# The first states come as diagonals from the host, and the factor e moves into an exponential

## What was changed

The diagonals become an input that the host lays out, of the first state itself. The builds on GpSimd, their stores and the waits for both are gone. The outer exponential gets a bias of 1.0, which is the factor e, and VectorE multiplies by the first state itself. The unscaled diagonals are read in a2 as before.

```diff
--- before.py
+++ after.py
@@ -40,7 +40,7 @@
 C_BL1, C_BL2, C_BF1, C_BF2, C_AB1, C_A, C_ST = 706, 707, 715, 716, 724, 732, 860
 C_B23 = 988
 C_IN = 990
-C_AM, C_NAP, C_STE = 990, 1118, 1246
+C_AM, C_NAP = 990, 1118
 
 AWK = {"wf2": 0, "w1": 1024}
 AWF = {"wl1": 0, "wl2": 1024, "wf1": 2048, "w2": 4096, "w3": 4224}
@@ -87,7 +87,7 @@
     din("fB23", (128, 128))
     dtmp("w1b", (1024, 8192), BF16); dtmp("w2b", (1024, 8192), BF16); dtmp("w3b", (1024, 8192), BF16)
     dtmp("swb", (768, 8192), BF16); dtmp("wab", (128, 32768), BF16)
-    dtmp("dgd", (1024, 1280), F32)
+    din("dgd", (1024, 1280))
     dtmp("cmat", (16, 2048), BF16); dtmp("b23b", (24, 2048), BF16); dtmp("bqb", (3, 4096), BF16)
     dtmp("xsd", (SLOTS * TILE, D), BF16); dtmp("yd", (SLOTS * TILE, D), F32)
     out_tok = nc.dram_tensor("out_tok", [TPC, D], F32, kind="ExternalOutput")
@@ -189,7 +189,6 @@
         st_c = [Sig(ctx, nc, f"c{h}_stored", values, 16) for h in range(2)]
         ld_cb = [Sig(ctx, nc, f"c_broadcast{i}", values, 16) for i in range(10)]
         ld_dg = [Sig(ctx, nc, f"diagonals{i}_loaded", values, 16) for i in range(2)]
-        st_dg = [Sig(ctx, nc, f"diagonals{i}_stored", values, 16) for i in range(2)]
         pre = [Sig(ctx, nc, f"weights_cast{i}", values, 16) for i in range(3)]
         ld_fw = [Sig(ctx, nc, f"expert_weights{i}_loaded", values, 16) for i in range(4)]
         ld_sw = [Sig(ctx, nc, f"shared_weights{i}_loaded", values, 16) for i in range(4)]
@@ -276,21 +275,12 @@
             ld_bi.inc(e.dma_start(out=BI[0:32, 128:256], in_=dr["bBg"][:, :]))
             ld_bi.inc(e.dma_start(out=BI[:, 256:384], in_=dr["fB23"][:, :]), "all")
 
-            def store_diagonals(dc):
-                e.wait_ge(po.sem, po.of("diag", dc))
-                st_dg[dc % 2].inc(e.dma_start(out=dr["dgd"][dc * 128:(dc + 1) * 128, :], in_=DIAG[dc % 2][:, :]), dc)
-
-            store_diagonals(0)
-            store_diagonals(1)
             e.wait_ge(ve.sem, ve.of("bias_rows", 3))
             for h in range(3):
                 st_bi.inc(e.dma_start(out=bass.AP(dr["bqb"], h * 4096, [[128, 32], [1, 128]]), in_=BIS[h][0:32, :]))
             for h in range(3):
                 st_bi.inc(e.dma_start(out=bass.AP(dr["b23b"], h * 8 * 2048, [[128, 128], [1, 128]]),
                                       in_=BIS[3 + h][:, :]), "all" if h == 2 else h)
-            for dc in range(2, NCK):
-                store_diagonals(dc)
-
         def broadcast_c(e, h, i):
 
             src = bass.AP(dr["cmat"], POOL_N[i] * 2048 + h * 1024, [[0, 128], [1, 1024]])
@@ -319,18 +309,7 @@
             for b in range(CASTS_FIRST):
                 cast_block(e, b)
 
-            def diagonals(dc):
-
-                if dc > 1:
-                    e.wait_ge(st_dg[dc % 2].sem, st_dg[dc % 2].of(dc - 2))
-                for i, n in enumerate(POOL_N):
-                    po.inc(e.tensor_scalar_mul(DIAG[dc % 2][:, i * 128:(i + 1) * 128], ID32, cf(C_STE + dc * 16 + n)),
-                           "diag", dc)
-
-            e.wait_ge(ve.sem, ve.of("factors"))
             for j in range(4):
-                diagonals(2 * j)
-                diagonals(2 * j + 1)
                 e.wait_ge(ac.sem, ac.of("cm", j))
                 if j > 0:
                     e.wait_ge(te.sem, te.of("bcsum", j - 1))
@@ -341,9 +320,6 @@
             e.wait_ge(st_c[0].sem, st_c[0].of(0))
             e.wait_ge(st_c[1].sem, st_c[1].of(1))
             e.wait_ge(st_bi.sem, st_bi.of("all"))
-            for b in range(2):
-                e.wait_ge(st_dg[b].sem, st_dg[b].of(6 + b))
-
 
         def a1_tensor(e):
             def transposes(j):
@@ -549,7 +525,6 @@
             e.wait_ge(ld_c.sem, ld_c.of("all"))
             ve.inc(e.tensor_scalar_min(cf(C_AM, 128), cf(C_A, 128), 0.0))
             ve.inc(e.tensor_scalar(cf(C_NAP, 128), cf(C_A, 128), 0.0, -1.0, ALU.max, ALU.mult))
-            ve.inc(e.tensor_scalar_mul(cf(C_STE, 128), cf(C_ST, 128), float(np.exp(1.0))), "factors")
             norm(1)
             norm(2)
             for j in range(4):
@@ -674,7 +649,7 @@
                 if q + 2 < 256:
                     exp1(q + 2)
                 e.wait_ge(ve.sem, ve.of("mid", q))
-                ac.inc(e.activation(RING[q % RING_A][:, :], RING[q % RING_A][:, :], AF.Exp), "g", q)
+                ac.inc(e.activation(RING[q % RING_A][:, :], RING[q % RING_A][:, :], AF.Exp, bias=1.0), "g", q)
                 if q % 16 == 8 and q < 240:
                     delta(q // 16 + 1)
 
@@ -745,7 +720,7 @@
                     e.wait_ge(te.sem, te.of("cb", q))
                     e.wait_ge(ac.sem, ac.of("g", q))
                     r = RING[q % RING_A]
-                    ve.inc(e.scalar_tensor_tensor(r[:, :], r[:, :], cf(C_STE + (k % NCK) * 16 + n), PS[2][:, :],
+                    ve.inc(e.scalar_tensor_tensor(r[:, :], r[:, :], cf(C_ST + (k % NCK) * 16 + n), PS[2][:, :],
                                                   ALU.mult, ALU.mult), "p", q)
                 if n == 0 and k > 0:
                     copy_out(k - 1)
@@ -1662,6 +1637,10 @@
     b[:, 256:384] = 1.0
     g["c_b16"] = b.astype(ml_dtypes.bfloat16)
     g["c_sel"] = np.repeat(np.eye(16, dtype=np.float32), 128, axis=1).astype(ml_dtypes.bfloat16)
+
+    dg = np.zeros((8, 128, len(POOL_N), 128), np.float32)
+    dg[:, p, :, p] = f("attn_a_state_init")[0].reshape(8, 128, 16)[:, :, list(POOL_N)].transpose(1, 0, 2)
+    g["dgd"] = dg.reshape(1024, 128 * len(POOL_N))
     g["bBg"] = np.concatenate([gamma.reshape(24, 128), lin_gamma.reshape(8, 128)])
     return {k: np.ascontiguousarray(v) for k, v in g.items()}
```

## The computation

```python
def celu(x):
    return jnp.where(x > 0, x, jnp.expm1(x))
...
h_prev = jnp.broadcast_to(state_init, (b,) + state_init.shape[1:])
Bm = x_trans @ W2 + b2
Cm = x_trans @ W3 + b3
delta = jax.nn.softplus(x_trans @ W1 + b1)
dB = delta[..., :, None] * Bm[..., None, :]
dA = jnp.exp(-celu(delta[..., :, None] * A[None, None]))
h_new = dA * h_prev[:, None] + x_trans[..., None] * dB
output = jnp.einsum('bln,bldn->bld', Cm, h_new)
```

## Baseline

| what | us |
|---|---|
| time, median of 3 | 3698.21 (3546.82 to 3740.87) |
| the profiled execution: its time | 3547.6 |
| its span (slowest core; the others from 3510.8) | 3546.0 |
| PE / PEld busy | 3031.4 / 1472.7 |
| DVE / ACT / POOL busy | 1349.8 / 1148.4 / 989.3 |

### Profiler output for the unedited kernel

How to read it: one execution, slowest core, us unless ns; L and a number is a source line. 1 busy time by engine, 2 the same in 40 slices (tenths; PEclk the granted TensorE clock), 3 DMA queues, 4 the chain that set the end, 5 groups by cost and what they waited for, 6 DMA issues and landing times.

```text
span 3546.0 us, 40617 instructions; the slowest of 8 cores (3510.8 to 3546.0 us)
## 1 busy us (share of the span) xinstructions
PE 3031.4 (85%) x14224; PEld 1472.7 (42%) x14224; DVE 1349.8 (38%) x1833; ACT 1148.4 (32%) x1519; POOL 989.3 (28%) x707
## 2 busy tenths in 40 slices
PE   4366899999878799999998977873889999999899
PEld 2122333333563345555543422321833555555444
DVE  6155777777632221111112226566432111111122
ACT  3155878878421122222221122220321222222211
POOL 2353666665315511111107400000021111111073
PEclk9688999999758899999999989887589999999999
DMA  9889985860445479999965220000011799999663
GB/s 186 122 114 158 143 134 81 113 95 15 95 132 166 151 252 311 316 313 317 314 236 193 65 95 0 1 1 34 39 72 53 255 317 312 313 317 313 245 194 108
DMA packets 113859, 593.47 MB, mean 167 GB/s; under 512 B 10459, under 2 KB 34331, under 8 KB 92155
## 3 DMA queue, kind: packets, MB, share of 16 engines
q0 software_dynamic: 37040, 406.15, 43.5%
q1 hardware_dynamic: 52990, 172.61, 14.9%
q10 hardware_dynamic: 23632, 12.12, 1.5%
HBM read 557.95 MB, written 162.19 MB: 203 GB/s over the span
## 4 chain that ended last, share of the span: by engine, by line
PE 78%; DVE 7%; DMA 5%; issue 3%; another core or an unknown queue 3%; POOL 2%; ACT 1%; SPq 0%; DVEq 0%; ACTq 0%; POOLq 0%
PE psum L609 12%; PE psum L998 12%; PE psum L1180 9%; PE psum L1164 9%; PE psum L1152 9%; PE psum L1014 6%; PE psum L1387 5%; PE psum L847 3%; PE psum L1166 2%; PE psum L1182 2%; PE psum L578 2%; PE psum L856 2%; PE psum L1411 1%; PE psum L1129 1%
## 5 line engine op out<-in xcount | busy, mean ns | idle before, releaser
L998 PE MATMUL psum<-XNT,FWR 128*128 128x512 bf16 x2048 | 474.4, 395 | 101.3 <-DVE PRB L1057 74.2
L784 POOL TENSOR_TENSOR RING<-RING,CBT 128x1024 f32<-128x1024 f32 x160 | 340.2, 2138 | 262.8 <-ACT RING L677 255.6
L609 PE MATMUL psum<-RING,DIAG 128*128 128x512 f32 x640 | 328.4, 639 | 80.3 <-DMA DIAG<-dgd 29.3
L1197 ACT ACTIVATE HB<-psum,RT 128x256 bf16<-128x256 f32 x368 | 174.6, 474 | 610.1 <-PE psum L1152 609.9
L998 PEld LDWEIGHTS psum<-XNT,FWR 128*128 128x128 bf16 x2048 | 206.0, 101 | 366.4 <-issue 143.5
L1164 PE MATMUL psum<-FWR,XST 128*128 128x512 bf16 x1472 | 349.2, 380 | 0.0
L1180 PE MATMUL psum<-FWR,HB 128*128 128x512 bf16 x1472 | 349.1, 380 | 0.0
L1076 POOL DMA_INDIRECT FWR<-w1b,RTI x46 | 43.2, 939 | 1068.8 <-DVE RT L944 576.5
L1152 PE MATMUL psum<-XST,FWR 128*128 128x256 bf16 x2944 | 333.4, 274 | 3.3 <-DVE XST L1211 3.1
L1211 DVE COPY XST<-psum 128x1024 bf16<-128x1024 bf16 x92 | 59.3, 686 | 708.3 <-PE psum L1129 708.3
L717 DVE SCALAR_TENSOR_TENSOR RING<-psum,CF,RING 128x1024 f32<-128x1024 f32 x256 | 320.1, 1277 | 11.7 <-ACT RING L663 11.5
(11 more groups left out here) (182 smaller groups left out, 3345.9 us busy)
## 6 DMA issues: line engine op xcount, KB each, us to landing
yd<-YS SPq DMA_DIRECT2D x92, 512.0 KB, 6.7
FWR<-swb SPq DMA_DIRECT2D x12, 2048.0 KB, 16.5
XSL<-xsd SPq DMA_DIRECT2D x46, 512.0 KB, 18.5
w1b<-fW POOLq DMA_DIRECT2D x8, 2048.0 KB, 26.5
w3b<-fW POOLq DMA_DIRECT2D x8, 2048.0 KB, 24.9
w2b<-fW POOLq DMA_DIRECT2D x8, 2048.0 KB, 22.9
WFB<-bW SPq DMA_DIRECT2D x32, 512.0 KB, 5.2
swb<-fSw POOLq DMA_DIRECT2D x6, 2048.0 KB, 43.7
```

What stands on the lines that cost most here:

```text
L609: m = e.matmul(PS[0][:, j * 512:(j + 1) * 512], stationary, what[:, j * 512:(j + 1) * 512], start=first, stop=last)
L784: po.inc(e.tensor_tensor(r[:, :], r[:, :], CBT[:, i * 1024:(i + 1) * 1024], ALU.mult), "p", q)
L998: mm = e.matmul(bank(2 * m + ic % 2), w[m][:, kc * 1024 + ic * 128:kc * 1024 + (ic + 1) * 128], XNT[:, kc * 2048 + tc * 512:kc * 2048 + (t ...
L1197: ac.inc(e.activation(HB[t % 2][:, hc * TILE:(hc + 1) * TILE], bank(2 + hc % 2)[:, 0:TILE], AF.Silu, bias=RT[:, B1S + t * 8 + hc:B1S + t * ...
```

## On the chip

Faster: a run takes 1.0% less time than it did.

The ratio of the kernel after to the kernel before is 0.9897, 95% interval 0.9866 to 0.9927: about 1% faster (1 - 0.9897), within the 2% line. The profiled executions are 3506.05 and 3547.6 us, 41.6 us apart. The plain medians (3661.75 of 11 and 3548.8 of 11) are not compared: they hold different shares of executions in which the cores of one die had a lower granted clock, and the ratio leaves those out.

What follows compares the result with a forecast made beforehand. It took the first stage as bound by the diagonals' round trip, with GpSimd waiting for stores in saturated DMA. The second stage starts 49 us earlier and gives back 3: 3547 minus 46, about 3500 us, range 3450 to 3640.

Steps and rivals of the forecast that it cites:

- The waits of TensorE for products, 31 and 25 us, would go: First stage: TensorE's waits for GpSimd's products behind the builds, 30.59 and 24.50 us, would go.
- Some 5 us would come back from the clock: End of the first stage: matmuls from 175.70 to 190 us need not run at the lower clock, some 5 us.
- the sum had 53 (56 less 3): First stage: 31 and 25 us of TensorE's waits go, less about 3 us for products that now wait for C.
- the forecast 58: First stage: by TensorE alone it would end near 133 us instead of 191.
- The bias rows' stores would land in 40 to 50 us without the diagonals in their queue: End of the first stage: these stores, issued at 83 to 88 us, would take 40 to 50 us instead of 72.
- The second stage would start 49 us earlier and give 3 us back: Second stage: starts near 142 us, 49 us earlier; its first loads meet the casts' tail, giving back 3 us.
- The removed traffic counted for nothing in the sum: First stage: eight stores of 640 KB go; the sum has no term of its own for their traffic.
- All later stages would keep their length: After the second stage's start: later stages unchanged, so 3547 minus 46 gives about 3500 us.
- the forecast 46 us: Whole kernel: the gain taken off 3547 us, with the second stage 49 us earlier and 3 us given back.
- The strongest way to the other side: Second stage: loads and clearing store meet casts; ends as late or some 25 us later, about 3575; over 2% slower: 0.07.

## Afterwards

### Why the prediction was right in its total and in its mechanism, and where a step missed

The main cause. GpSimd built the diagonals into two buffers, and could refill one only when the store of it had landed. Those stores landed late because five casts of expert weights were issued in the same stage and kept DMA full. TensorE's products stood behind GpSimd in that loop. This was shown: with only the casts moved out of the first stage, and builds, stores and waits all kept, the DMA share from 50 to 150 us fell from 1.00 and 1.06 to 0.34 and 0.33, the stores of diagonals landed in 3.0 us (median), TensorE began the second stage at 133.8 us against 189.1 before (132.1 after), and the kernel took 0.9844 of its time. In that run the stores of the bias rows and of C became fast as well, so the 0.9844 is more than the loop. The change breaks the same loop by taking away builds and stores and took 0.9897 (0.9866 to 0.9927). What counts is when the loop ends, and not that the products stood in it: with the products put ahead of the builds, TensorE waited 48.6 us for GpSimd at the end of the stage instead, and the ratio was 0.9994.

- **The waits of TensorE for products, 31 and 25 us, would go.** Right. On the slowest core of each kernel the distance from the first product to the second shrank by 30.4 us (80.00 to 133.56 before, 77.94 to 101.11 after) and that from the second to the third by 24.6 us (to 173.72 and to 116.65). TensorE began the second stage at 132.1 us (mean of the cores) where "near 133" was said.
- **Some 5 us would come back from the clock.** Missed. The stretch from the third product to the second stage shrank only from 17.4 to 16.3 us. The granted clock in that stretch rose only from 0.70 (174 to 191 us) to 0.77 (117 to 133 us). Eight matmuls in it took 3.58 us in both kernels, where eight of the same form took 1.89 us shortly before in the kernel after, so they still ran at the lower of the clock's two levels (1.2 and 2.4 GHz). Before them the engine had stood idle for VectorE between pairs (0.79 and 0.35 us after, 0.58 and 0.35 before). The stage still ended where it was forecast. The two distances gave 55.0 us where the sum had 53 (56 less 3), the first product was 2.1 us earlier as well, and 1.2 us came from this stretch: 58.25 us in all (191.16 - 132.91) for the forecast 58. That is in part luck, as the 2.1 us were in no term.
- **The bias rows' stores would land in 40 to 50 us without the diagonals in their queue.** This is the step that failed: they took 70.4 us (72.4 before). What they stood behind was not the diagonals but the casts, in another queue: with the casts moved away and the diagonals kept, the same stores took 1.6 us. The diagonals had held up only the three smaller stores ahead of them (66.2 us before, 29.0 after), and the larger ones behind them landed only 2 us sooner for it. So VectorE entered the second stage at 152.2 us (mean) and not at 142.
- **The second stage would start 49 us earlier and give 3 us back.** It started 42.9 us earlier and ended 44.1 us earlier, so in sum it gave nothing back. In between it gave back 14 us (the first group only 28.8 us earlier) and won it again. The waits of the first 330 us show both, as means of the cores: GpSimd's for the broadcasts of C grew from 4.3 to 19.7 us, and TensorE's for diagonals fell from 22.1 to 10.1 us. The failed step above cost nothing: with the wait for the bias stores moved off the engines, the stage began 11.3 us earlier and ended 4.7 us later, at a ratio of 0.9896. The start of the second stage is bound by its loads in a full DMA: its share was 0.89 and 0.97 in the two slices from 150 us on.
- **The removed traffic counted for nothing in the sum.** That was too simple. With the eight stores alone put back, unpaced, and the wait for them at the stage's end, TensorE began the second stage at 132.3 us as in the kernel after, and still 20.3 of the 44.1 us went; the ratio was 0.994. How much of this is the traffic and how much the wait for the last store was not taken apart. With the builds alone put back nothing went beyond 3.4 us and the ratio was 0.9898. The rest, about 20 us (44.1 - 20.3 - 3.4), is left for the two together, builds that wait for landings; no run has both without the wait between them.
- **All later stages would keep their length.** Nearly: of 44.1 us at the end of the second stage 34.8 us were left at the end of the span. From the end of the second stage on, the profiled executions of the eight kernels took 2609 to 2622 us (mean of cores), 2609 before and 2619 after, with no order by what was changed. With the products put ahead of the builds, a kernel as slow as before, these stages took 2622. What makes this scatter stays open.

The forecast of 3500 us stands beside 3506.05 us of the profiled execution. That it is so near is in part luck. Of the forecast 46 us the mean of the cores shows 34.8: the second stage started 6.1 us later than was said, gave back 4.2 us less (its end came 1.2 us further ahead than its start, for the 3 us), and the later stages lost 9.3 us. The slowest core fell by 41.5 us. The strongest way to the other side, that an earlier second stage meets the casts and the clearing store, was real as a mechanism and wrong as a size. With the clearing store moved to the middle of that stage its first group was done 15.4 us earlier and it ended 11.4 us earlier, but the kernel's time did not fall (0.989 from two executions).

### What to carry to other kernels

When an engine waits for a store to land, ask first what else DMA is doing there, since a bulk transfer in another queue can set the latency of every small one. Moving that bulk transfer was worth more here (0.9844, 0.9822 to 0.9867) than removing the stores of the diagonals that suffered from it (0.9897, 0.9866 to 0.9927). The two together were not tried. And a stage that starts earlier gains only if the loads that it opens with can be had earlier as well; look at the DMA share on both sides of the border.

### What the runs showed of the hardware that was not expected

Beside the casts a small store landed no sooner than a large one: 32 KB took 70.4 us (three such stores one behind the other), and 640 KB took 38.81 us for the first of the paced stores and 76.5 us as the median of eight issued without pacing, all as 128 rows; without the casts the small and the paced large ones took 1.6 and 3.0 us. The eight paced stores beside the casts had a median of only 16.4 us, as the later ones fell where the DMA share was 0.45. That the rows of a store, not its bytes, count is a reading of these numbers that no run took apart.

GpSimd's builds of 128x128 cost 5.8 us for ten while DMA was full (before) and 5.8 us with the casts moved away, so only the waits around them differed. The bias of 1.0 in the outer exponential was free: its mean stayed at 1.04 us (1045 ns before, 1044 after).
